# The last chunk's hidden tiles of a CIN tower: SBUF or PSUM

### Which function is being tuned?

```python
def _cin(x, Ws, bs):
    F0 = x.shape[1]
    h = x
    outs = []
    ...
        z = jnp.einsum('bfd,bgd->bfgd', x, h)
        cur = jax.nn.relu(jnp.einsum('bfgd,fgl->bld', z, Wr) + b[None, :, None])
        if i != n - 1:
            h = cur[:, :L // 2]
            direct = cur[:, L // 2:]
        else:
            direct = cur
        outs.append(direct)
    return jnp.concatenate(outs, axis=1).sum(-1)
...
h = jnp.concatenate([z, dense_ctx], axis=1)
h = jnp.maximum(h @ W_top1 + b_top1, 0.0)
h = jnp.maximum(h @ W_top2 + b_top2, 0.0)
y = h @ W_top3
```

### What was edited?

The four tiles of `h_last` leave SBUF. The straight h of both layers goes to the lower half of `self_ps`, a bank that holds the last chunk's own copy of x during layer 0; the turned h of a layer goes to the upper half of the bank that this layer is contracted in. ScalarE's program changes its order: the direct half of layers 0 and 1 of the last chunk is evicted between the straight and the turned h, where it was evicted after one or more roundings.

```diff
-        h_last = [[sb(f"h{layer + 1}_last{i}", [P, COLS[LAST]]) for i in range(2)] for layer in range(2)]
...
         last_bank2 = ps[0][:, 0:COLS[LAST]]
+        assert 2 * COLS[LAST] <= CH
+        h_last = [[self_ps[:, 0:COLS[LAST]], ps[layer][:, COLS[LAST]:2 * COLS[LAST]]] for layer in range(2)]
...
             relu_h(0, LAST)
             for j in first[1:]:
                 split_hi(j, c)
+            relu_direct0(LAST)
             relu_h_turned(0, LAST)
             splits1 = splits(1, LAST)
-            split_hi(splits1[0], LAST)
-            relu_direct0(LAST)
-            for j in splits1[1:]:
+            for j in splits1:
                 split_hi(j, LAST)
             second = [j for j in jobs[2][c][BEFORE:] if j.split]
             for j in second[:AHEAD]:
                 split_hi(j, c)
             relu_h(1, LAST)
+            relu_direct1(LAST)
             relu_h_turned(1, LAST)
             for j in second[AHEAD:]:
                 split_hi(j, c)
             splits2 = splits(2, LAST)
             split_hi(splits2[0], LAST)
-            relu_direct1(LAST)
             split_hi(splits2[1], LAST)
             relu2(c)
```

### What did one profiled run look like?

How to read it: one execution, slowest core, us unless ns; L and a number is a source line. 1 busy time by engine, 2 the same in 40 slices (tenths; PEclk the granted TensorE clock), 3 DMA queues, 4 the chain that set the end, 5 groups by cost and what they waited for, 6 DMA issues and landing times.

```text
span 220.7 us, 2110 instructions; the slowest of 8 cores (204.4 to 220.7 us)
## 1 busy us (share of the span) xinstructions
PE 187.2 (85%) x690; PEld 129.4 (59%) x690; DVE 157.3 (71%) x169; ACT 119.4 (54%) x178; POOL 151.9 (69%) x99
## 2 busy tenths in 40 slices
PE   0395091598999999999999999999999998798785
PEld 0141070486498766356668685677587567556574
DVE  0423130699879947999758959998854899999920
ACT  2314000593976723978574579786536934676321
POOL 3787771084999985399988728979860678695820
PEclk9998556568888888888888888888888899999999
DMA  5658989799873999736999623091024000000000
GB/s 78 222 54 210 235 146 177 190 204 224 183 91 77 214 186 210 155 31 167 182 180 211 114 92 87 0 215 24 0 57 144 0 0 0 1 0 3 0 0 0
DMA packets 17374, 24.08 MB, mean 109 GB/s; under 512 B 11686, under 2 KB 13502, under 8 KB 16372
## 3 DMA queue, kind: packets, MB, share of 16 engines
q1 hardware_dynamic: 16083, 23.61, 50.6%
q0 software_dynamic: 1280, 0.33, 2.2%
HBM read 23.35 MB, written 0.58 MB: 108 GB/s over the span
## 4 chain that ended last, share of the span: by engine, by line
PE 56%; DVE 13%; issue 10%; another core or an unknown queue 8%; ACT 7%; POOL 4%; POOLq 1%; ACTq 0%
PE ps_layer L850 50%; DVE z_pool L746 6%; POOL z_loQ L538 4%; DVE z_nat L746 3%; DVE z_ps L746 2%; ACT w_hi L575 2%; PE ps_layer L865 2%; DVE w_lo L735 1%; PE ps_layer L867 1%; ACT z_hiQ L583 1%; ACT h_turned L608 1%; PE h_straight L926 1%; ACT h_last L608 1%; PE self_ps L908 1%
## 5 line engine op out<-in xcount | busy, mean ns | idle before, releaser
L538 POOL TENSOR_TENSOR z_loQ<-z_pool,z_hiQ 128x1024 fp32r<-128x1024 f32 (+1 forms) x53 | 112.2, 2133 | 47.4 <-ACT z_hiQ L583 47.0
L850 PE MATMUL ps_layer<-z_nat,w_all 128*128 128x512 f32 (+2 forms) x142 | 65.5, 599 | 14.9 <-issue 7.6
L583 ACT ACTIVATE z_hiQ<-z_pool 128x1024 fp32r<-128x1024 f32 (+1 forms) x53 | 48.7, 926 | 32.9 <-DVE z_pool L746 30.8
L850 PE MATMUL ps_layer<-z_hiQ,w_hi 128*128 128x512 f32 (+1 forms) x112 | 46.0, 421 | 6.2 <-ACT z_hiQ L583 6.2
L850 PEld LDWEIGHTS ps_layer<-z_nat,w_all 128*128 128x128 f32 (+1 forms) x142 | 31.9, 234 | 32.7 <-issue 28.9
L530 POOL DMA_INDIRECT emb<-table,table_rows x40 | 38.8, 970 | 9.0 <-issue 8.4
L850 PE MATMUL ps_layer<-z_hiQ,w_lo 128*128 128x512 f32 (+1 forms) x112 | 40.9, 376 | 0.0
L850 PE MATMUL ps_layer<-z_loQ,w_hi 128*128 128x512 f32 (+1 forms) x112 | 37.2, 431 | 0.3 <-POOL z_loQ L538 0.2
L850 PEld LDWEIGHTS ps_layer<-z_hiQ,w_hi 128*128 128x128 f32 x112 | 23.6, 211 | 14.3 <-ACT z_hiQ L583 10.2
L746 DVE TENSOR_TENSOR z_nat<-x_quad,h_straight 128x1024 f32<-128x1024 f32 (+1 forms) x14 | 14.3, 1024 | 20.1 <-ACT h_straight L600 20.1
L850 PEld LDWEIGHTS ps_layer<-z_loQ,w_hi 128*128 128x128 f32 x112 | 21.9, 211 | 9.6 <-issue 5.6
(11 more groups left out here) (54 smaller groups left out, 182.8 us busy)
## 6 DMA issues: line engine op xcount, KB each, us to landing
x_quad<-x_rows SPq DMA_DIRECT2D x6, 640.0 KB, 17.8
x_quad<-x_rows SPq DMA_DIRECT2D x6, 576.0 KB, 18.0
w_all<-w SPq DMA_DIRECT2D x8, 320.0 KB
x_shift<-x_rows SPq DMA_DIRECT2D x4, 468.0 KB
x_shift<-x_rows SPq DMA_DIRECT2D x2, 936.0 KB
x_quad<-x_rows SPq DMA_DIRECT2D x4, 320.0 KB, 5.3
x_quad<-x_rows SPq DMA_DIRECT2D x4, 288.0 KB, 5.1
emb<-table,table_rows POOLq DMA_INDIRECT x40
```

The costliest lines, as they stand in the source:

```text
L538: nc.gpsimd.tensor_tensor(part(z_lo, j, c), z_of(j, c), part(z_hi, j, c).bitcast(F32), ALU.subtract).then_inc(lo_made[PSPLIT], 1)
L583: nc.scalar.activation(part(z_hi, j, c), z_of(j, c), ACT.Copy).then_inc(hi_made[j.kind], 1)
L850: mm = nc.tensor.matmul(bank, w[0:rows, at + t, :], z[:, t, :], start=first and n == 0, stop=last and n == len(tiles) - 1)
```

### What were the times without the change?

| What | Value |
|---|---|
| time, median of 3 runs | 214.77 us (213.54 to 222.64) |
| span of the profiled execution, slowest core | 220.7 us |
| spans of cores 0 to 3, at a granted TensorE clock of 0.94 to 0.95 | 204.4 to 210.0 us |
| spans of cores 4 to 7, at a granted clock of 0.83 to 0.84 | 219.4 to 220.7 us |
| TensorE matmul busy | 187.2 us (85%) |
| VectorE busy | 157.3 us (71%) |
| ScalarE busy | 119.4 us (54%) |
| GpSimd busy | 151.9 us (69%) |

### What did the forecast say?

The prediction took VectorE to set the pace in the last 35 us. It shed 12.4 us there, less 0.5 us for later turned h and 3.5 us taken back, leaving about 8.4 off 214.4: 206.0 us, range 203.0 to 209.8.

### Faster or slower?

Faster: a run takes 5.1% less time than it did.

With the last chunk's h tiles in PSUM the kernel takes 201.58 us (median of 6 runs, 199.95 to 204.06) where the kernel before takes 214.8 us; the ratio is 0.949, 95% interval 0.938 to 0.960. That is 1.4 us under the low end of the forecast range, 203.0 us.

The account below looks back on a forecast made before the run.

Parts of the forecast that it names:

- the dear products: Last 35 us: products with h_last in SBUF cost 894 to 2751 ns, against 686 and 1207 ns with a PSUM operand.
- what VectorE sheds: Last 35 us: the 17 products fall from 25.6 to 13.2 us at the PSUM price, so VectorE sheds 12.4 us.
- the price of the new order: Last chunk: direct halves evicted ahead of the turned h hold the turned products back; 0.5 us allowed.
- The way to a slower kernel: ScalarE's evictions into PSUM banks also read, and later turned h, stall hand-overs beyond the gain; about 216 us, chance slower 0.02.
- how much the other engines take back: Last 35 us: GpSimd's subtractions, ScalarE's roundings and TensorE's contraction end the waits, taking back 3.5 us; GpSimd has 6.3 us idle.
- a drop of 8.4 us: Whole kernel: the net gain expected off an undisturbed 214.4 us, giving 206.0 us.

### Why the forecast had the cause right and the gain too small

**The main cause.** Products of x and h with both operands in SBUF waited for GpSimd's subtractions. With the h of the last chunk in PSUM its 17 products went from 25.6 to 13.1 us, and the last stretch (from the first product of chunk 3's layer 2 to the end) from 51.9 to 41.3 us. Three runs carry it. With h put back in SBUF and only the new order of ScalarE's work kept, the products took 25.3 us and the kernel 219.35 us, beside 218.45 us for the kernel before, timed on the same chip. With h in SBUF, but GpSimd's subtractions of that stretch cut to 16 columns, which leaves most remainders out of the result, the products took 13.3 us and the stretch 41.17 us. With h in PSUM and the same cut they took 13.0 and 41.10 us. So the products are dear only where h lies in SBUF and GpSimd works beside them.

**Right: what holds the products up.** The forecast read the dear products as VectorE losing SBUF access to GpSimd. The trace of the kernel with only the new order shows a turn-taking by whole instructions: a product that takes 0.68 us when it meets nothing lasted 2.87 us, and ended 0.56 us after the GpSimd subtraction that it met. The Trainium skill, "SBUF — State Buffer", section "Who interferes with whom", states that a VectorE instruction with two SBUF inputs contends with a GpSimd instruction that reads SBUF, that one with at most one SBUF input (outside the two-port modes) does not, and that the lock is exclusive. The traces agree with all three: 2.87 us with two SBUF inputs, 0.68 us with one beside running subtractions, and ends that follow each other.

**Right: what VectorE sheds.** The forecast priced the products at those with an operand in PSUM and had 12.4 us; VectorE's busy time in the stretch fell by 12.5 us.

**Right in size, but not shown to reach the end: the price of the new order.** The forecast allowed 0.5 us for the later turned h. VectorE waits 1.74 us for the first turned h of the last chunk, and waited 1.19 us before: 0.55 us. But the new order alone, with h in SBUF, lengthened the stretch only from 51.92 to 52.12 us, and with GpSimd's subtractions cut it took 41.17 us in the old order and 41.10 us in the new one. The way to a slower kernel that the forecast named, evictions into PSUM banks that are also read, did not show: those of the turned h took 432 ns where they took 466 ns into SBUF.

**Wrong: how much the other engines take back.** The forecast let GpSimd, ScalarE and TensorE take back 3.5 us beside that 0.5 us, bounding the gain by their idle time. In the stretch VectorE's idle time grew by 12.5 - 10.7 = 1.8 us in all: the 0.55 us, and about 1.3 us in place of the 3.5 us. These are a wait of 0.64 us for ScalarE's rounding, and the last sum, which waits 2.78 us where it waited 2.20. Two readings behind the 3.5 us were off. GpSimd's busy time was itself inflated by the turns that it waited, which the forecast allowed for in words but not in the sum: 30.64 us before, 26.56 us after for the same 14 subtractions, and cutting them away in the changed kernel moved the stretch by only 0.16 us. And TensorE's busy share was read as if it were work: at the same granted clock of 1.00 it showed 42.61 us in the stretch with h in SBUF and the new order and 38.16 us in the changed kernel, for the same matmuls. The list below shows one reason: a matmul of 256 columns is counted for 0.28 us although the next can start 0.12 us after it, so that part of a pause counts as busy. The forecast also started from 214.4 us, a figure that stands in no run; the median is 214.8 us.

**What bounds it now.** TensorE shows no idle time for 28.9 us. Its matmuls of 256 columns follow each other every 0.12 us (list in order of time, changed kernel: start us, us):

```profile
187.15 0.28 PE L853 MATMUL ps_layer<-z_hiQ,w_lo 128*128 128x256 f32 x1
187.26 0.28 PE L853 MATMUL ps_layer<-z_hiQ,w_hi 128*128 128x256 f32 x1
187.38 0.28 PE L853 MATMUL ps_layer<-z_hiQ,w_lo 128*128 128x256 f32 x1
187.50 0.28 PE L853 MATMUL ps_layer<-z_hiQ,w_hi 128*128 128x256 f32 x1
```

VectorE, with 4.6 us idle in these 28.9 us, seems off the path, and GpSimd is ruled out by the cut. That TensorE sets the end is read from the chain and this spacing; no run shortened its work. The granted clock is no part of these 10.7 us: with h in SBUF and the new order the stretch ran at a granted 1.00, as in the changed kernel, and still took 52.12 us.

**What stays open.** The forecast had a drop of 8.4 us. The stretch accounts for 10.7 us, which is 5.0% of 214.8 us and agrees with the ratio of 0.949; the two medians lie 13.2 us apart, a ratio of 0.938 at the edge of the interval. Part of the other 2.5 us may be the clock. On three of the eight cores of the kernel before the stretch took 1.5 us longer, 53.4 us, because over about 4 us of the dense layers TensorE showed a granted clock of 0.57 to 0.62 there, against 1.00 on the other cores: four matmuls took 0.85 us where they take 0.45, as at 1.2 in place of 2.4 GHz. Before that TensorE had paused up to 0.97 us at a time, on cores that fell and on cores that did not; in the changed kernel it showed no pause there, and the clock fell on no core. No run isolates this. The rest lies ahead of the stretch, which the change does not touch, and may be scatter: in one execution of the changed kernel the cores enter the stretch up to 10.5 us apart.

### What carries over to other kernels?

When an elementwise instruction of VectorE takes several times its usual duration with no wait in front of it, look whether both inputs lie in SBUF and GpSimd works beside it; one operand in a free part of a PSUM bank takes it out of GpSimd's way, and shortens GpSimd's instructions too. Price the gain by the same shape with an operand in PSUM, and do not take the busy time of GpSimd or of TensorE in the old trace as what they need, since both hold waits. Here, in a chain of engines that feed each other, 10.7 of the 12.5 us that the slowest one shed reached the end, and then another engine's instructions followed each other without a gap.

### What did the runs show of the hardware?

- The delay is counted inside the instruction and not as a wait: with no idle time ahead of them, three 128x512 products with h in SBUF show 2268 ns on average, where the same shape with an operand in PSUM shows 686 ns.
- It strikes by timing, not by instruction: with ScalarE's order changed, the mean of the 128x512 products into z_nat went from 894 to 1665 ns and that of those into z_ps from 2268 to 1541 ns, while the sum over all 17 stayed, 25.6 and 25.3 us.
- It works both ways: GpSimd's 128x1024 subtractions averaged 2671 ns beside products with both operands in SBUF and 2400 ns beside products with one in PSUM, the 128x512 ones 1582 and 1316 ns. Cut to 16 columns, each took 0.22 us with h in PSUM, and some took up to 0.78 us with h in SBUF.
- ScalarE wrote the h tiles a little faster into PSUM than into SBUF: 432 in place of 466 ns for 32x256, 438 in place of 465 ns for 64x256.
